# A graph layer on one core: groups of padding edges are skipped, and the first gathers wait only for the stored rows

### What does this kernel compute?

```python
edge_index = jnp.stack([src, dst])
xn = layernorm(x)
# gnn: the mean of xn[src] over the edges of each destination, then three products
msg_sum = segment_sum(xn[src], dst, n);  mean = msg_sum / maximum(cnt, 1)
gnn = relu(relu(mean @ W_l.T + b_l + xn @ W_r.T) @ W_ln.T + xn)
# mix: linear attention; k and v are normalised by head, and kv sums over ALL nodes
q, k, v = split(xn @ w_qkv + b_qkv)
kv = einsum(ln(k), ln(v)) / n;  ret = q @ kv + xn
mix = gelu(ret @ w1 + b1) @ w2 + b2 + xn
x = x + gnn + mix
# ffn: a shared expert and the best 2 of 8 experts for each row of layernorm(x)
return x + shared(ln(x)) + routed(ln(x))
```

### Which lines change?

The three padding groups are no longer summed, placed or added: VectorE skips their windows, copies and adds, TensorE skips their sums and places, and the first group's full one-hot with its sums (`extra`) is skipped too. The semaphores that these steps would have counted up (`added`, `part`, `oneh`, `pass_`, `placed`, `idx`) start higher by three. The clearing of the three ring buffers goes. The first lists of b = 0, 1 and 2 are those of iteration 1, so that `next_rows` is skipped for them in iteration 0, and the gathers of b = 3 of iteration 0 and of the groups of iteration 1 no longer wait for sums of padding. Nothing behind the key/value stage's first iteration is edited.

```diff
@@ -424,6 +424,10 @@
 
             return it if b < PADG else it + 1
 
+        def padding_only(it, b):
+
+            return RING * it + b < PADG
+
         def shelf_of(it):
 
             return (it * -1 + (NI - 1 + SHELF)) & (SHELF - 1)
@@ -466,8 +470,8 @@
             def first_lists():
 
                 for b in range(RING):
-                    sp.dma_start(idx_s[:, b, :], idx[RING * NI - 1 - b:RING * NI - b, :, :].squeeze(0)
-                                 ).then_inc(S["idxin"], 16)
+                    row = RING * NI - 1 - (b + RING if b < PADG else b)
+                    sp.dma_start(idx_s[:, b, :], idx[row:row + 1, :, :].squeeze(0)).then_inc(S["idxin"], 16)
 
             def shelf_lists():
 
@@ -682,8 +686,6 @@
             nc.gpsimd.memset(ones_s[:, :], 1.0).then_inc(S["const"], 1)
             nc.gpsimd.memset(eps_s[:, :], EPS)
             nc.gpsimd.memset(zero_s[:, :], 0.0).then_inc(S["const"], 1)
-            for b in range(PADG):
-                nc.gpsimd.memset(ring[b][:, :, 0:D], 0.0)
             for b in range(RING):
                 last = nc.gpsimd.memset(ring[b][:, :, D:RW], 1.0)
             last.then_inc(S["const"], 1)
@@ -698,7 +700,7 @@
             pool.wait_ge(S["xnst"], 16 * (NT // XCH))
             group = pool.alloc_register("group")
             pool.reg_mov(group, 2 + PADG)
-            pool.sem_inc(S["idx"], RING + 1)
+            pool.sem_inc(S["idx"], RING + 1 + PADG)
             pool.wait_ge(S["idxin"], 16 * RING)
 
             def gather_edges(b):
@@ -1066,8 +1068,9 @@
             V.tensor_scalar(tile_i[:, NS:], gneg_s, -1.0, None, ALU.mult)
             own.step(V.tensor_reduce(wide_s, span4_s, AX, ALU.max))
             V.tensor_scalar(span_s[0:1, :], tile_i[0:1, :], 7, None, ALU.arith_shift_right).then_inc(S["span"], 1)
-            dve.sem_inc(S["added"], 1)
-            dve.sem_inc(S["part"], 1)
+            for n in ("added", "part"):
+                dve.sem_inc(S[n], 1 + PADG)
+            dve.sem_inc(S["oneh"], PADG)
 
             own.step(V.tensor_tensor(flag_s, gmax_s, gneg_s, ALU.add))
             own.step(V.tensor_scalar(flag_s, flag_s, float(P), None, ALU.is_ge))
@@ -1289,31 +1292,36 @@
             start = at_group(0, 0)
             hi = dve.value_load(span_s[0:1, start:start + 1], min_val=0, max_val=NT - 1)
             dve.reg_mov(last_r, hi)
-            extra(start, hi)
             dve.reg_mov(several[0], 0)
-            window(start, 0)
-            window(at_group(0, 1), 1)
+            if not padding_only(0, 0):
+                extra(start, hi)
+            for b in range(2):
+                if not padding_only(0, b):
+                    window(at_group(0, b), b)
             look_up(0)
 
             def kv_iteration(it):
                 edges = begin(it)
                 state(edges, 1)
                 for b in range(RING):
-                    keep_part(edges, b)
-                    next_rows(it + 1, b)
+                    if not padding_only(it, b):
+                        keep_part(edges, b)
+                        next_rows(it + 1, b)
                     for j in SLOT[b]:
                         m = KT * it + j
                         if m:
                             scale(m - 1)
                         squares(m)
                         if j == SLOT[b][0] and (it, b) != (KI - 1, RING - 1):
-                            finish(edges, b)
+                            if not padding_only(it, b):
+                                finish(edges, b)
                             if b == RING - 2:
                                 look_up(it + 1)
                             if b < RING - 1:
                                 state(edges, b + 2)
-                            narrow(edges, b + 2)
-                    if (it, b) != (KI - 1, RING - 1):
+                            if not padding_only(it, b + 2):
+                                narrow(edges, b + 2)
+                    if (it, b) != (KI - 1, RING - 1) and not padding_only(it, b + 1):
                         prepare_rest(edges, b + 1)
                 rest_later(edges)
 
@@ -1709,7 +1717,8 @@
         @block.tensor
         def _(pe):
             mm = nc.tensor.matmul
-            pe.sem_inc(S["pass_"], RING)
+            pe.sem_inc(S["pass_"], RING + PADG)
+            pe.sem_inc(S["placed"], PADG)
             pe.wait_ge(S["wts"], WTS)
             pe.wait_ge(S["const"], 3)
             pe.wait_ge(S["span"], 2)
@@ -1803,7 +1812,11 @@
             def kv_iteration(it):
                 edges = begin(it)
                 for b in range(RING):
-                    aggregate(edges, b)
+                    if padding_only(it, b):
+                        if b == 0:
+                            word.look_up(it + 1)
+                    else:
+                        aggregate(edges, b)
                     for j in SLOT[b]:
                         m = KT * it + j
                         if m + 1 < NT:
@@ -1813,7 +1826,7 @@
                         project(m)
                         if m >= 2:
                             k_v(m - 2)
-                        if j == SLOT[b][0] and (it, b) != (KI - 1, RING - 1):
+                        if j == SLOT[b][0] and (it, b) != (KI - 1, RING - 1) and not padding_only(it, b):
                             place(edges, b)
 
             word.look_up(0)
```

### What did one profiled run look like?

One profiled execution on the slowest core, in us unless ns is written; L12 is line 12 of the kernel. 1 busy time (PEld: TensorE's weight loads), 2 busy tenths in 40 slices (PEclk: granted clock), 3 DMA queues, 4 the chain that ended last, 5 costly groups with the idle time before them and its releaser, 6 DMA issues.

```text
span 2551.9 us, 61074 instructions
## 1 busy us (share of the span) xinstructions
PE 2140.8 (84%) x13164; PEld 1654.9 (65%) x13165; DVE 1103.1 (43%) x4278; ACT 768.7 (30%) x1954; POOL 1777.2 (70%) x1786
## 2 busy tenths in 40 slices
PE   0888666777999999999999999999999956389979
PEld 0444445555777777777777777777777733277868
DVE  8555444344454444444444444444444322222321
ACT  4344222222333323332333233333323201022323
POOL 1477577777777777777777777777777777557720
PEclk9999678888999999999999999999999976699989
DMA  8333344444656665666566656655665553778844
GB/s 264 98 105 107 100 117 118 117 117 150 188 159 179 189 182 159 180 182 187 157 183 184 185 157 182 184 170 166 189 182 164 167 144 107 243 222 273 266 108 134
DMA packets 273733, 424.97 MB, mean 167 GB/s; under 512 B 76425, under 2 KB 202185, under 8 KB 272938
## 3 DMA queue, kind: packets, MB, share of 16 engines
q0 software_dynamic: 94880, 231.75, 33.1%
q1 hardware_dynamic: 172058, 183.19, 22.3%
q10 hardware_dynamic: 6384, 6.42, 0.7%
HBM read 380.74 MB, written 40.48 MB: 165 GB/s over the span
## 4 chain that ended last, share of the span: by engine, by line
PE 41%; issue 20%; POOL 14%; DVE 10%; DMA 6%; DVEq 5%; ACT 1%; SPq 1%; POOLq 1%; ACTq 0%
POOL region L709 10%; PE p_agg L1729 6%; PE p_y L1966 5%; DMA region<-xn_d,idx_s 5%; PE p_h L1922 4%; PE p_y L1928 3%; PE p_h L1955 3%; PE p_agg L1766 3%; PE p_h L2053 3%; POOL out_rows L737 2%; DVEq L171 2%; PE p_a L2084 2%; POOL slot_d L728 2%; PE p_t L1769 1%; PE p_h L2118 1%
## 5 line engine op out<-in xcount | busy, mean ns | idle before, releaser
L709 POOL DMA_INDIRECT region<-xn_d,idx_s x1566 | 1500.4, 958 | 593.0 <-issue 455.8
L1729 PE MATMUL p_agg<-region,winhot 128*32 128x258 f32 x3168 | 317.4, 423 | 101.0 <-DMA region<-xn_d,idx_s 91.5
L1158 DVE TENSOR_TENSOR late<-late,p_agg 128x258 f32 x218 | 92.2, 423 | 545.6 <-issue 357.7
L1966 PE MATMUL p_y<-region 128*128 128x256 f32 x1280 | 293.5, 382 | 0.0
L1766 PE MATMUL p_agg<-part_s,placehot 96*128 96x258 f32 x528 | 183.9, 431 | 127.5 <-DVE part_s L1223 103.9
L1729 PEld LDWEIGHTS p_agg<-region,winhot 128*32 128x32 f32 x3168 | 119.4, 116 | 251.5 <-issue 195.7
L1966 PEld LDWEIGHTS p_y<-region 128*128 128x128 f32 x1280 | 239.9, 190 | 47.6 <-issue 16.6
L888 ACT ACTIVATE work<-p_h,b1s_s 128x128 f32<-128x128 f32 x384 | 109.8, 368 | 505.4 <-PE p_h L1922 505.4
L1955 PE MATMUL p_h<-wkv_s,region 128*128 128x256 f32 x960 | 229.3, 389 | 1.7 <-issue 1.7
L1928 PE MATMUL p_y<-w2s_s,work 128*128 128x256 f32 x768 | 203.7, 390 | 0.0
L1955 PEld LDWEIGHTS p_h<-wkv_s,region 128*128 128x128 f32 x960 | 177.4, 191 | 40.3 <-issue 19.1
(11 more groups left out here) (302 smaller groups left out, 3192.3 us busy)
## 6 DMA issues: line engine op xcount, KB each, us to landing
region<-in_w1p SPq DMA_DIRECT2D x60, 1024.0 KB, 7.2
region<-in_w2p SPq DMA_DIRECT2D x60, 1024.0 KB, 6.9
region<-xn_d,idx_s POOLq DMA_INDIRECT x1566
rows_s<-slot_d SPq DMA_DIRECT2D x40, 258.0 KB
region<-in_x SPq DMA_DIRECT2D x7, 896.0 KB, 12.8
xn_d<-region ACTq DMA_DIRECT2D x7, 896.0 KB, 4.1
rows<-in_x SPq DMA_DIRECT2D x49, 128.0 KB
xnr_s<-xn_d SPq DMA_DIRECT2D x49, 128.0 KB
```

Of the source, the lines that this page charges most:

```text
L709: pool.indirect_dma_start(out=ring[b][:, u, 0:D], out_offset=None, in_=xn_d, in_offset=IND(ap=idx_s[:, b, u:u + 1], axis=0)).then_inc(s_ro ...
L1729: m = mm(p_win[j * WIN:(j + 1) * WIN, :], winhot[:, b % 2, PARTS[j][r], :], ring[b][:, PARTS[j][r], :], start=r == 0, stop=r == len(PARTS[ ...
L1966: m = mm(p_y[:, h, :], hid2_s[:, j, h * P:(h + 1) * P], w2p_s[0][:, j, :], start=j == 0 and h == 0, stop=j == KF - 1, skip_group_check=True)
```

### How long did it take before?

| | us |
|---|---|
| median of 3 runs | 2553.2 (2552.99 to 2556.0) |
| the profiled execution | 2553.87 |
| its span, first to last instruction | 2551.9 |
| PE busy | 2140.8 (84%) |
| PEld busy | 1654.9 (65%) |
| DVE busy | 1103.1 (43%) |
| ACT busy | 768.7 (30%) |
| POOL busy | 1777.2 (70%) |
| mean granted clock of TensorE | 0.923 of full |

### Faster or slower?

The edit saved 0.58% of the run time.

| | before | after |
|---|---|---|
| median of 4 runs, us | 2554.6 (2552.99 to 2556.52) | 2541.09 (2536.31 to 2542.42) |
| profiled execution, us | 2553.87 | 2541.45 |
| its span, us | 2551.9 | 2539.3 |
| first sum of the main loop, us | 313.55 | 302.96 |
| from there to the end of the span, us | 2238.35 | 2236.34 |

The ratio is 0.9942 with a 95% interval of 0.9929 to 0.9955: faster by 13.5 us, 2541.1 where 2542.9 was forecast, and inside the forecast range. Of the 12.6 us between the two spans 10.6 are gained before the main loop and 2.0 in it. The lines of the code have moved by two to nine: 709 is now 711, 1262 is 1265, 1286 is 1289, 1785 is 1794, 1729 is 1738, 1766 is 1775.

What follows compares the result with a forecast made beforehand. VectorE was taken to set the time up to 81 us, then a VectorE-ScalarE round trip per tile, with gathers slower near the stage's end. 8.8 - 0.8 + 1.3 + 1.0 = 10.3 us, median 2542.9, range 2538 to 2549.

Steps and rivals of the forecast that it cites:

- The start of the chain: Before the null weights: one-hot, matmuls, add and windows go, two register loads stay exposed; 8.8 us sooner.
- The port: List preparation: GpSimd's early gathers beside VectorE's small operations cost 0.8 us, between 0 and 6.0.
- The first iteration: Key/value stage's first iteration without padding sums: 1.3 us gained, between 0.4 and 2.9.
- The gather stream: Key/value stage's end: gathers gain 1.8 us on the sums, the last gather wait shrinks; 1.0 us, between 0 and 1.3.
- rival D: Key/value stage: only removed work counts, gathers bring nothing, TensorE's last waits stay; 2543.9 us, counted within the forecast's 82 in 100.
- The reset: Main loop's start: GpSimd idles 16.99 us for the first sum, so its earlier gain is lost there.
- rival A: Gathers pace everything behind, so GpSimd's whole 29 us head start counts: 2524 us; 3 in 100.
- The unchanged main loop: The 2,240 us behind the key/value stage begin from the same state; a length differing by over 3 us means wrong.
- B: First iteration: TensorE stays at its lower clock, six tiles cost 9.5 us, no change at 2552.4; 11 in 100 with similar causes.
- C: List preparation: each of 18 gathers shuts VectorE out for 0.96 us, 17.3 in all: 2559.4 us; 4 in 100.

Runs made afterwards that it cites:

- no_onehot: Kernel before with only the first group's one-hot pass left out, other sums of padding and the late first gather staying: 2548.39 us, ratio 0.996.
- late_chain: Kernel after with the first group's one-hot, its twelve matmuls (over zeros) and add put back, gathers still early: 2570.95 us, ratio 1.0053.
- late_gathers: Kernel after with its first gather made to wait for the third projection, no padding work returning: 2550.4 us in five runs, ratio 0.9966.
- after_at_1572: Kernel after with 94 one-column memsets at VectorE's start, putting its main loop at the kernel before's position: 2541.58 us, ratio 0.993.
- before_at_1664: Kernel before with 92 one-column memsets at VectorE's start, moving its main loop to instruction 1664: 2556.34 us, ratio 0.9991.
- pe_shift7: Kernel after with seven small matmuls of zeros on TensorE ahead of the key/value stage: 2538.73 us, ratio 0.9938.
- late_chain_at_1606: late_chain with 117 one-column memsets at VectorE's start, moving its main loop to instruction 1606: 2548.81 us, ratio 0.9965.
- dve_shift11: Kernel after with 11 one-column memsets of an unused tile at the start of VectorE's program: 2579.98 us, ratio 1.01.
- dve_shift58: Kernel after with 58 one-column memsets of an unused tile at VectorE's start, moving its main loop to instruction 1536: 2528.12 us, ratio 0.9894.

### Why was the prediction right, and where it was not?

*The start of the chain* (8.8, less 0.8 for the port): null weights forecast at 73.07, found at 73.01, 8.03 us sooner. Both register loads are exposed, as chosen. That the two numbers agree so closely is partly luck: the two loads took 1.87 us (71.14 to 73.01) where 1.54 was put down, since the first grew by an issue gap of 0.40 at 71.82, and the preparation ended only some 0.4 later where 0.8 was put down for the port. no_onehot, which takes this pass alone away, gains 9.8 at the first sum, and late_chain, which keeps it, loses 8.1 there (311.03 against 302.96).

*The port* (0.8, between 0 and 6.0): the preparation began 0.11 later than before and its last operation 0.45 later, so it lost 0.34 us beside the 18 gathers. That these are the cause is shown by late_gathers, which has no gather there. VectorE's timelines, first and last operation of the preparation, before, after and late_gathers:

```profile
46.79 0.97 DVE L1062 TENSOR_REDUCE w1s_s<-w2s_s 128x266 f32<-128x798 f32 x1
...
69.20 0.29 DVE L1134 CAST node_s<-work 96x266 f32<-96x266 int32 x1
```

```profile
46.90 0.97 DVE L1064 TENSOR_REDUCE w1s_s<-w2s_s 128x266 f32<-128x798 f32 x1
...
69.65 0.30 DVE L1137 CAST node_s<-work 96x266 f32<-96x266 int32 x1
```

```profile
47.25 0.97 DVE L1065 TENSOR_REDUCE w1s_s<-w2s_s 128x266 f32<-128x798 f32 x1
...
69.67 0.29 DVE L1138 CAST node_s<-work 96x266 f32<-96x266 int32 x1
```

From start to start that is 22.41, 22.75 and 22.42 us. The forecast was on the right side of its bounds. The larger contact shows on the other engine: the gather that starts at 64.94 lasts 2.77 us where 0.95 is usual. It began within an operation of VectorE that reads two tiles, and ended 1.14 behind that operation's end:

```profile
64.75 1.82 DVE L1125 TENSOR_TENSOR work<-dst_s,w1s_s 128x1596 f32<-128x1596 int16 x1
```

*The first iteration* (1.3): the first row of line 1289 came 8.43 sooner, the fifth 9.78, so 9.78 - 8.03 = 1.75 us. The 0.4 ahead of the first row is there (8.43 - 8.03), the two middle steps gave 0.64 for 0.5, and the step of 5.29 is 4.58, 0.71 for 0.44.

*The gather stream* (1.0): the fourth group at 98.99 (99.3 forecast), and the last step of the stage 5.33 us for 6.23, 0.90 returned. TensorE has no wait for a gather between 76 and 292. late_gathers shows that this term is small only because the head start was there: without it the gathers take the whole gain back. The prediction named the gathers a refinement of 1 us (its rival D put their worth near nothing); in truth the chain without them gains nothing at the first sum (314.33), and they without the one-hot pass's removal at most 2.5 us (late_chain, 311.03), of 10.6 together, since the stream of gathers, 7.57 us a group, was already as late as the chain. (At most, because late_chain has the rest of the change too: its null weights start 0.95 us sooner than before, and its first iteration has no sums of padding.)

*The reset* and the end of it: 8.03 + 1.75 + 0.90, with 0.1 lost on the way, make the 10.6 at the first sum, forecast 10.3. GpSimd idles 18.07 there; of the 28.7 us by which its gathers began sooner 10.6 are left at the loop's first gather (316.32 to 305.73), and the other 18 came to nothing. That answers rival A.

*The unchanged main loop* is the step that failed, by a little. The profiled pair differs by 2.0, under the bound of 3 that the prediction gave. But the medians say more: before's 2556.1 to 2557.65 on the experiments' chips less 2.0 of overhead and 313.55 make 2240.6 to 2242.1, after's 2541.09 to 2541.95 less 2.1 and 302.7 make 2236.3 to 2237.2; the profiled execution of before, 2553.87, was quicker than most of that kernel's runs. The loop is thus some 3 to 5 us shorter, at or beyond that bound. "Begin from the same state" holds for the data and GpSimd, not for where the code lies. That after_at_1572 keeps the 3 to 5 us (2541.58 - 2.1 - 301.59 = 2237.9) speaks against VectorE's position as their cause. By the same working the loops of no_onehot and before_at_1664, which keep the sums of padding and with them TensorE's program of before, take 2242.5 and 2240.5, and those of late_gathers, pe_shift7 and late_chain_at_1606, which do not, 2234.3 to 2235.1. So the shorter loop goes with leaving out the three groups' work, and not with the one-hot pass or the early gathers. The mean granted clock does not go with it (0.925 in no_onehot, 0.922 in late_gathers). What the cause is stays open; TensorE's program, shorter by the removed matmuls, was not put back to its length at before's place.

*Rivals.* B: the first four projection matmuls took 3.71 us, as long as the 3.78 before at a granted clock of 0.50, although the granted clock of 78 to 83 reads 1.00 here (in pe_shift7, with 3.78, it reads 0.50). What made them slow is not shown. But the stretches behind ran at full clock (length, busy us of PE, PEld, DVE, ACT and POOL, granted clock, DMA share, GB/s):

```profile
83.00:97.00 14.00, 11.41 (x43) 6.01 (x41) 7.28 (x15) 7.85 (x16) 0.00 (x0) 1.00 0.00 1
97.00:103.00 6.00, 4.70 (x29) 2.13 (x28) 3.45 (x10) 2.63 (x6) 3.10 (x4) 1.00 0.14 44
```

TensorE was busy 11.41 of 14 us without the sums. C: 0.34 us where it needed 11.1. The Trainium skill ("SBUF — State Buffer", section "Who interferes with whom") has the two engines exclude each other for whole instructions when VectorE is in a two-port mode; were each of the 18 gathers to hold VectorE up so, the preparation would have lost 17.3 us. The trace shows contact, and a fiftieth of that price. D: the wait at the last iteration is gone, so the gathers did bring something.

The 10.3 were thus found as 10.6, and the loop's share came on top without being forecast. That it was small is no merit of the reasoning: the same edit with eleven instructions more ahead of the loop (dve_shift11) would have put it 37 us wrong.

### What carries over to other kernels?

When a change shortens one of two streams that meet, look up how late the other one already is: here one half alone moved the meeting point by nothing, the other by at most 2.5 us, both by 10.6. A point at which an engine idles for another (18 us here) bounds what a head start can bring, and the sum may stop there. After an edit, compare also the stages that it does not touch: removing or adding instructions in front of a loop moves the loop's code, and that may outweigh the edit.

### What did the runs show of the hardware?

The time of a loop can depend on where VectorE's code for it lies. The loop is about 468 instructions; its length was 2224 us from position 1536, 2236 from 1478, 2271 from 1489, with no other difference than memsets done before. VectorE stalls "by issue" in each of these kernels, in front of partly different operations, and what seems to decide is whether TensorE waits for the operation behind the stall: the two kernels with stalls of up to 2 us in front of the copy have loops that are, by their medians, some 22 and 39 us longer than after's. The page's row of the instruction queue (transfers, MB, share) goes with it for the best one, first after, then dve_shift58:

```profile
q14 instruction: 380, 3.11, 0.4%
```

```profile
q14 instruction: 324, 2.65, 0.3%
```

It has 56 transfers of 8.2 KB (3.11 MB / 380) fewer, about one for each iteration of the loop. The Trainium skill ("Runtime: NRT & Kernel Launch", section "Instruction fetch mechanics") describes an instruction memory of two blocks of 256 instructions and a stall when a branch leaves it. Its block is 16 KiB; a load here is 8.2 KB, half of that. A loop of 468 that needs one load more or fewer in each iteration fits the 324 and the 380, but late_chain and dve_shift11 also make 380 loads and are the slowest, so the count alone does not give the time. The exact rule stays open: the positions are counted in the program as built, no view of the profile shows them, and one rule drawn from them was refuted.
